# Masks for local attention put into PSUM by products on tiles of the array instead of products over all of it

**Profiler page.** How to read it: one execution, slowest core, us unless ns; L and a number is a source line. 1 busy time by engine, 2 the same in 40 slices (tenths; PEclk the granted TensorE clock), 3 DMA queues, 4 the chain that set the end, 5 groups by cost and what they waited for, 6 DMA issues and landing times. The chain is left out here.

```text
span 5283.0 us, 215436 instructions
## 1 busy us (share of the span) xinstructions
PE 4702.6 (89%) x79056; PEld 3397.6 (64%) x79056; DVE 3876.1 (73%) x8260; ACT 3187.6 (60%) x6716; POOL 2745.1 (52%) x3885
## 2 busy tenths in 40 slices
PE   3568949999999999999999999999999576999996
PEld 2557736676767676776767676767676454666665
DVE  5984567777777777777777777777777566777775
ACT  1002526676767777667777677766776444777675
POOL 0004116666666666666666666666665325555552
PEclk6996969999999999999999999999999788999998
DMA  1000125455545454545454545455554003444442
GB/s 58 16 1 19 41 59 139 134 132 134 131 131 137 124 141 127 141 128 142 127 140 128 139 128 141 127 136 131 136 133 122 16 7 90 115 112 114 113 112 77
DMA packets 708752, 564.99 MB, mean 107 GB/s; under 512 B 227460, under 2 KB 633704, under 8 KB 707848
## 3 DMA queue, kind: packets, MB, share of 16 engines
q1 hardware_dynamic: 694920, 538.05, 38.4%
q10 hardware_dynamic: 13312, 22.02, 1.3%
HBM read 360.07 MB, written 200.02 MB: 106 GB/s over the span
## 5 line engine op out<-in xcount | busy, mean ns | idle before, releaser
L2128 POOL TENSOR_TENSOR L_qk<-L_cos_part,L_sin_part 128x512 f32<-128x512 f32 x896 | 1128.1, 1273 | 168.8 <-DVE L_sin_part L2013 168.6
L1798 ACT ACTIVATE L_squares<-L_ps_q 128x512 f32<-128x512 f32 x896 | 534.7, 597 | 964.9 <-PE L_ps_q L1539 958.7
L1539 PE MATMUL L_ps_q<-L_w_qkv,L_xT 128*128 128x512 f32 x1792 | 971.8, 625 | 20.9 <-DVE L_sin_part L2013 9.8
L2119 POOL TENSOR_TENSOR L_qk<-L_qk,L_rnorm 128x1024 f32<-128x1024 f32 (+1 forms) x512 | 864.2, 1688 | 20.3 <-POOL L_rnorm L2109 0.5
L1574 PEld LDWEIGHTS L_ps_t<-L_ident,L_qk 128*128 128x128 f32 x3584 | 445.4, 141 | 476.1 <-issue 372.8
L2012 DVE TENSOR_TENSOR L_cos_part<-L_ps_q,L_rot 128x512 f32<-128x512 f32 x896 | 610.4, 681 | 38.7 <-POOL L_rot L2138 34.4
L2013 DVE TENSOR_TENSOR L_sin_part<-L_ps_q,L_rot 128x512 f32<-128x512 f32 x896 | 610.1, 681 | 0.0
L2014 DVE TENSOR_REDUCE L_sumsq<-L_squares 128x8 f32<-128x512 f32 x896 | 605.7, 676 | 0.0
L2103 POOL TENSOR_TENSOR L_nw_a<-L_rnorm 128x32 f32<-128x32 f32 (+1 forms) x256 | 59.6, 233 | 1007.9 <-ACT L_rnorm L1828 1007.7
L1574 PE MATMUL L_ps_t<-L_ident,L_qk 128*128 128x128 f32 x3584 | 538.9, 273 | 3.1 <-DVE z L2076 2.1
L1809 ACT ACTIVATE L_qkT<-L_ps_t 128x512 f32<-128x512 f32 x896 | 530.5, 592 | 13.9 <-PE L_ps_t L1574 13.7
(11 more groups left out here) (289 smaller groups left out, 8977.7 us busy)
## 6 DMA issues: line engine op xcount, KB each, us to landing
L_val<-v_rows SPq DMA_DIRECT2D x896, 260.0 KB, 3.9
v_rows<-L_val SPq DMA_DIRECT2D x384, 260.0 KB, 2.1
v_rows<-L_val SPq DMA_DIRECT2D x512, 65.0 KB, 2.0
L_rot_base<-in_rot SPq DMA_DIRECT2D x256, 128.0 KB, 2.1
v_rows<-L_val SPq DMA_DIRECT2D x128, 130.0 KB, 2.1
L_x_in<-x_rows SPq DMA_DIRECT2D x512, 32.0 KB, 1.7
mid_rows<-z SPq DMA_DIRECT2D x256, 64.0 KB, 1.6
L_f_in<-mid_rows SPq DMA_DIRECT2D x256, 64.0 KB, 2.0
```

Of the source, the lines that this page charges most:

```text
L1539: nc.tensor.matmul(ps_q[j % 2][:, :], xT[:, parity(t), :], w_qkv[:, 0:2, 256 * j:256 * j + 256], start=True, stop=True).then_inc(S["proj_p ...
L1798: nc.scalar.activation(squares[:, j % 2, :], ps_q[j % 2][:, :], ACT.Square).then_inc(S["sq_done"], 1)
L2119: nc.gpsimd.tensor_tensor(v, v, r, ALU.mult).then_inc(S["normed"], 1)
L2128: nc.gpsimd.tensor_tensor(qk[:, t % 2, h, s, :], cos_part[:, j % 2, :], sin_part[:, j % 2, :], ALU.add).then_inc(S["added"], 1)
```

**Starting point.**

| | before |
|---|---|
| median of 3 runs | 5283.05 us (5280.88 to 5283.13) |
| the profiled execution | 5284.81 us, span 5283.0 us |
| PE busy (share of the span) | 4702.6 us (89%) |
| PE weight loads (PEld) | 3397.6 us (64%) |
| DVE busy | 3876.1 us (73%) |
| ACT busy | 3187.6 us (60%) |
| POOL busy | 2745.1 us (52%) |

**Computes.**

```python
bk2, bv2 = (look(bk), look(bv))          # each window sees itself and the window before it
mask = (it < jb) | (it > jb + w) | (jb == -1)   # causal, at most w back, nothing before the sequence
sim = jnp.einsum('bhwie,bhwje->bhwij', bq, bk2) * QK_SCALE
sim = jnp.where(mask, -jnp.finfo(sim.dtype).max, sim)
attn = jax.nn.softmax(sim, -1)
out = jnp.einsum('bhwij,bhwje->bhwie', attn, bv2)
```

**Modification.** The mask array of 16 tiles becomes three slots: slot 1 holds the mask of an ordinary window, slot 2 that of a sequence's first window, and slot 0 is rewritten by POOL twice per block and sequence (for tile 0 with slot 2, for tile 2 with slot 1; slot + slot keeps 0 at 0 and the large negative value large). The two products over 128 rows and 128 columns with 256 moving columns in bfloat16 become one product per array tile, W columns wide, each with 64 rows of the identity and the same 256 moving columns: 8 of them for W = 32, 4 for W = 64. The register that picked the tile's mask is gone, since the slot follows from the tile's parity. A semaphore increment that nobody waits for now stands in PE's queue ahead of the products.

```diff
-        masks = sb("masks", [128, NP, 2 * W], BF16)
+        masks = sb("masks", [128, 3, 2 * W], BF16)
...
-                def of_sequence(t):
-
-                    return ds((t.turn * 2 + t.step % NP) % NP, 1) if isinstance(t, Tile) else slice(t % NP, t % NP + 1)
-
                 def scores(k, T, hf):
...
                         wait(pe, S["shifted"], halves(k, t, h - 1))
                         wait(pe, S["kprev_done"], count(k, t, 1, 0))
-                        for p in range(2):
-                            nc.tensor.matmul(S_VIEW[:, p, :, :], ident_bf[:, :], masks[:, of_sequence(t), :].to_broadcast([128, HU, 2 * W]), start=True, stop=False)
+                        pe.sem_inc(S["pe_turn"], 1)
+                        for a in range(NB):
+                            for p in range(2):
+                                rows, v = slice(64 * p, 64 * p + 64), 0 if a == 0 and parity(t) == 0 else 1
+                                nc.tensor.matmul(S_VIEW[W * a:W * a + W, p, :, :], ident_bf[rows, 64 * p:64 * p + W], masks[rows, v:v + 1, :].to_broadcast([64, HU, 2 * W]), start=True, stop=False)
                         pe.wait_ge(consts_in, CONSTS)
...
+                def mask_of_first_window(k, T):
+
+                    t = T - AT_NORMED // 2
+                    if t in (0, 2) and live(k, t):
+                        wait(pool, S["score_ps"], halves(k, t - 2, 1))
+                        nc.gpsimd.tensor_tensor(masks[:, 0, :], masks[:, 2 - t // 2, :], masks[:, 2 - t // 2, :], ALU.add)
+
...
+                    if hf == 0:
+                        mask_of_first_window(k, T)
                     to_unit_length(k, T, hf)
```

More of the change, by code:

```diff
@@ L1226, in local_block_stage @@
             "rep_in", "wq_in0", "wq_in1", "wv_in0", "wv_in1", "wo_in", "wf_in", "wd_in", "xin_in0", "xin_in1", "rot_in0", "rot_in1", "fin_in", "mid_stored", "new_stored",
-            "v_stored00", "v_stored01", "v_stored10", "v_stored11", "v2_in00", "v2_in01", "v2_in10", "v2_in11", "sp_turn",
+            "v_stored00", "v_stored01", "v_stored10", "v_stored11", "v2_in00", "v2_in01", "v2_in10", "v2_in11", "sp_turn", "pe_turn",
             "xT_ps", "proj_ps", "qkT_ps", "v_ps", "score_ps", "pT_ps", "pv_ps", "oT_ps", "y_ps", "fT_ps", "gate_ps", "up_ps", "down_ps",
@@ L1367, in _ @@
                 sp.dma_start(ident_bf[:, :], tables["ident_bf"]).then_inc(consts_in, 16)
-                sp.dma_start(masks[:, :, :], tables[f"masks{W}"].rearrange("t p k -> p t k")).then_inc(consts_in, 16)
+                sp.dma_start(masks[:, 1:3, :], tables[f"masks{W}"]).then_inc(consts_in, 16)
                 sp.dma_start(frame[:, :], tables[f"frame{W}"]).then_inc(consts_in, 16)
@@ L2227, in rotary_table, with window_masks @@
     return out.reshape(n, 256).astype(np.float32), frame.reshape(128, 1).astype(np.float32)
[L2230 to L2237, removed]
+def window_masks(window):
+    r, c = np.arange(128)[:, None] % window, np.arange(2 * window)[None, :]
+    near = (c >= r) & (c <= r + window)
+    m = np.stack([np.where(near, 0, -1e30), np.where(near & (c >= window), 0, -1e30)], 1)
+    return m.astype(np.float32).astype(mybir.dt.np(BF16))
 def shape_constants():
@@ L2247, in shape_constants @@
         c[f"rot{w}"], c[f"frame{w}"] = rotary_table(w)
-        c[f"masks{w}"] = window_masks(w, 16)
+        c[f"masks{w}"] = window_masks(w)
     return c
```

**Estimate beforehand.** The prediction took TensorE to bound the kernel where the change acts. Its terms, 56 + 15 - 25 = 46 us, less about 2 us lost in waits elsewhere, gave 5239 us, range 5195 to 5275.

**Effect.** Change in run time: -0.44%.

| | before | after |
|---|---|---|
| median of 6 runs each | 5281.94 us (5277.67 to 5283.13) | 5259.02 us (5256.78 to 5265.46) |
| ratio, 95% interval | | 0.9956 [0.9946, 0.9967] |
| span of the profiled execution | 5283.0 us | 5257.8 us |
| PE busy, instructions | 4702.6 us, 79056 | 4656.7 us, 81616 |
| DVE busy | 3876.1 us | 3876.4 us |

The change takes 22.9 us off. That lies in the range of 5195 to 5275 us, at its slower side: 44 us had been forecast.

The account below looks back on a forecast made before the run.

Parts of the forecast that it names:

- The price of the masks: From last full-array product to first score product: 0.31 us instead of 0.42, 0.11 less in each of 512 halves, 56 us.
- The step that failed: In the first layer's local blocks TensorE is busy 2980 of 3100 us, so shortening its queue shortens the run nearly fully.
- 2 us lost in waits: Of the 46 us summed gain, about 2 us were expected to fall into waits elsewhere.
- The semaphore increment: New in TensorE's queue: free if hidden in the drain, else half a register operation, 512 x 0.05 = 25 us, counted.
- The register operations that went: Mask-picking operations before the mask loads: exposed, since loads there take 0.31 us rather than 0.21; up to 34 us, 15 counted.
- The slower case: Increment waits for the product ahead, holding back weight loads some 0.25 us per half: 5340 us; slower by over 0.2%: 0.11.

**Why the prediction was right in its direction, with a gain nearly twice the measured one.**

The main cause of the outcome: the new mask products free 0.10 us of TensorE's queue in each half (the work on one half of a tile's heads, with one call of `scores`) of the first layer and 0.085 us in each of the second, 49 us in 512 halves. But in one half of four another chain sets the pace, and the kernel became only 22.9 us faster (5281.9 to 5259.0), where 44 had been forecast.

- **The price of the masks was right, but for 0.01 us.** The forecast took 0.42 us from the last full-array product to the first score product, and 0.31 us after the change, because the array's drain between full products and tiles would move ahead of the masks and not vanish. The trace after has 0.32 us, with 0.20 us up to the masks instead of 0.11 and 0.12 us instead of 0.31 for them. The drain belongs to the change to tiles: where full-array masks were put back behind the new semaphore increment, the way from the up projections to them was 0.22 us, as before without an increment, and not 0.31.
- **The step that failed: that what shortens TensorE's queue shortens the run nearly in full**, with 2 us lost in waits. TensorE's busy share of 96% in that stretch is a mean over four kinds of halves. After the up projections, ScalarE's Gelu and VectorE's gating, statistics and normalisation take a fixed time until TensorE may transpose the attention's output: 4.36 us before and 4.36 us after the change. The Gelu starts ahead of the masks, so shorter masks do not bring this chain forward. In that half the distance from the q and k transposes to the output transposes grew, in the median, from 0.467 to 0.591 us, which takes the 0.10 us back: from masks to masks this half took 8.45 us before and after, while the other three kinds became 0.09 to 0.11 us shorter. With the full-array masks put back in just the halves that hold the up projections, a quarter of all, the kernel took 5249.6 us, no more than with tiles, and the stretch again 4.36 us.
- **Proof by taking the chain away.** With VectorE's statistics moved into the time in which it waits for the Gelu, the changed kernel took 5228.0 us and the kernel before 5268.6. Beside the shorter chain the masks on tiles are worth 40.6 us, beside the chain as it was 22.9: some 18 of the missing 26 us went there. The loops in the traces bear 15 of these 18 us: 1.9 us in each of six blocks of the first layer, and 3.5 us in the second layer.
- **The rest, some 8 us, is only located.** In the second layer the local saving is 0.085 us in 128 halves, 11 us, of which its loop kept 4.9 us, and 8.4 us with the statistics moved, so that some 3 us are still missing. (What the move brought back there had been lost ahead of the value products behind the scores, too: TensorE's waits for them grew from 2.2 to 9.7 us with the tiles, and were 3.3 us with the statistics moved.) And where the code is not in a loop, at the ends of the stages, TensorE waited with no releaser in the profile for 29.6 us in place of 20.4 (780 to 1340 and 4050 to 4400 us): the first block took 551.2 us instead of 547.4, while later ones became 4.7 us shorter. With tiles in the loops alone these waits were 19.4 us and the kernel took 5254.0 us, with a spread too wide to price them. With tiles everywhere and a second increment they were 23.7 us, and the first block took 545.1, so what sets these waits stays open.
- **Two terms were mis-sized and nearly cancelled.** The semaphore increment was charged with 25 us: it costs nothing that shows, since with a second one beside it the kernel took 5256.4 us, no more than the 5259.0 with one. The register operations that went were credited with 15 us: they were worth nothing, since in the kernel before the masks took 0.31 us up to the scores in every kind of half of the first layer, and the time ahead of them rose by the same 0.09 us in all of them, whether register operations had stood there or not. The two mask loads took 0.31 us rather than 0.21 because they had begun earlier ahead of their products, by 0.21 us instead of 0.11, under a longer product: with full-array masks put back there without any register operation they took 0.31 us again.
- **The slower case did not come.** An increment that holds the next weight loads until the product ahead has left the array would have shown, between the last full-array product and the masks, as a longer distance than 0.20 us, which is one product (0.11) and the drain (0.09).

**What to carry to other kernels.**

A share of 96% busy does not mean that every stage of a pipelined loop is bound by that engine: look at each kind of half or tile by itself, and ask of each what ends the last wait there and whether it was started before or after the spot that is made faster. A short wait of the busiest engine can hide under the modelled end of its last matmul; the distance between the starts of two groups shows it when idle time does not. And where another engine idles right ahead of a chain that holds back the busiest one, moving small work into that idle time may be worth more than the change itself: on top of the tiles it was worth 31 us, and the tiles 23, while in the kernel before it brought only 13.

**What the runs showed of the hardware.**

- Going from full-array products to 64x32 tiles cost 0.09 us beyond the streaming of the last product (0.20 us with it, where full-array products follow each other at 0.11), whether masks or scores came next (0.20 us up to the masks after the change; 0.31 us from two full-array masks to the scores before it); the semaphore increments, one or two, fitted into that time (0.20 us with either).
- Eight tile products of 256 bfloat16 columns each delayed the scores by 0.12 us, about as much as one such product over the full array (0.11 us).
- In the straight-line code of the first block TensorE stood still for up to 3.5 us at a time with no releaser in the profile, mostly right after the long runs of tile products. The kernels with more such products there waited longer (12.0 us before, 11.3 with tiles for the masks in the loops alone; 19.0 after, 14.8 with a second increment); the spread between the last two, with the same products, leaves the cause open. The Trainium skill, Runtime: NRT & Kernel Launch, "Instruction fetch mechanics", says that sequential fetch is hidden because dispatch is slower than the refill. If these waits are fetches, the trace differs from it; that they are was not shown by a run.
